# One gathered column in 96 of layer 0 fetched row by row by SyncE, with its row numbers loaded a group ahead

## The edit

Layer 0 gets a `SideRows` too: with a period of 24 groups, 15 columns (the last of groups 27, 51, ... 147 of the first list and 195, 219, ... 387 of the second) are not gathered by GpSimd but fetched by SyncE as 128 one-row DMAs each, 5 or 6 rows in each of 24 groups, ending four groups ahead of the use. The class is recut: `load` reads the registers of group g + 1's five or six rows, after the fetches of group g and ahead of the wait for the scan and the store of group g; `fetch` only issues. Layer 1 uses the same two calls, where before it loaded 16 registers every third group just ahead of the fetches. To make room, the node rows for the product beside the edges have one buffer in place of two, and their load moves by two groups.

```diff
-    def fetch(self, queue, engine, g, until_used):
+    def portion(self, g):
+        if g < 0:
+            return None
         i = max(k for k, start in enumerate(self.starts) if start <= g)
         after = g - self.starts[i]
...
+            return None
+        first, part = after // self.every * SIDE_LOAD, after % self.every
+        return i, first + SIDE_LOAD * part // self.every, first + SIDE_LOAD * (part + 1) // self.every
+
+    def load(self, queue, engine, g):
+        mine = self.portion(g)
+        if mine:
+            i, r0, r1 = mine
+            if g == self.starts[i]:
+                queue.wait_ge(self.numbers_landed[i % 2], (i // 2 + 1) * 16)
+            _, self.loaded = self.nc.values_load_multi_w_load_instructions(
+                self.numbers[0:1, i % 2, r0:r1], engines=(engine,), min_val=0, max_val=self.s.nodes - 1,
...
+    def fetch(self, queue, g, until_used):
+        mine = self.portion(g)
+        if mine:
+            i, r0, r1 = mine
+            if g == self.starts[i] and i >= 2:
                 until_used(queue, next(u for u, k in self.uses.items() if k == i - 2))
-        first, part = after // self.every * SIDE_LOAD, after % self.every
-        if part == 0:
-            _, self.loaded = self.nc.values_load_multi_w_load_instructions(
-                self.numbers[0:1, i % 2, first:first + SIDE_LOAD], engines=(engine,), min_val=0,
...
+            for r, number in zip(range(r0, r1), self.loaded):
+                queue.dma_start(self.rows[r:r + 1, i % 2, :], self.table[bass.ds(number, 1), :]
+                                ).then_inc(self.landed[i % 2], 16)
+        if g + 2 in self.starts[1:]:
+            self.take_numbers(queue, self.starts.index(g + 2))
...
+        gap = (first.groups, first.groups)
+        by_sync = SideRows(nc, ctx, semaphore, s, mem, "sync0", 3, 3, mem.h_dram, place_of, s.groups, gap)
+        sides = (by_sync,)
...
-                for j in range(J):
+                for j in range(J - any(g in side.uses for side in sides)):
                     pool.indirect_dma_start(rows[:, ch, j, :], None, mem.h_dram,
...
-                pe.wait_ge(landed[ch], (g // CH + 1) * (16 * J))
+                pe.wait_ge(landed[ch], gathers_until(sides, g) * 16)
                 reach(pe, hT_ready[k], g // 2)
+                source = [rows[:, ch, j, :] for j in range(J)]
+                for side in sides:
+                    if g in side.uses:
+                        source[J - 1] = side.wait_landed(pe, g)
                 for j in range(J):
-                    t = pe.transpose(turned[k][:, j, :], rows[:, ch, j, :], mem.ident)
+                    t = pe.transpose(turned[k][:, j, :], source[j], mem.ident)
...
             load_nodes(0)
+            by_sync.take_numbers(sp, 0)
+            by_sync.load(sp, mybir.EngineType.SP, 0)
             for g in range(s.groups):
                 ch, (edges, c) = g % CH, column_of(g)
+                if g == first.groups - 2:
+                    sp.wait_ge(index_made, 1)
+                by_sync.fetch(sp, g, until_turned)
+                by_sync.load(sp, mybir.EngineType.SP, g + 1)
                 sp.wait_ge(scanned, (g + 1) * J)
                 sp.dma_start(run_rows(mem.best_dram[edges.n][0:edges.rows, :], edges.columns)[:, c * H:(c + J) * H],
                              best[:, ch].rearrange("p j h -> p (j h)")).then_inc(stored[ch], 16)
-                for u, first_tile, tiles in unit_at(g, 0):
+                for u, first_tile, tiles in unit_at(g, 2):
...
             by_sync.take_numbers(sp, 0)
+            by_sync.load(sp, mybir.EngineType.SP, 0)
             for g in range(s.groups):
                 load(g // CH, g % CH, g < full_groups)
-                by_sync.fetch(sp, mybir.EngineType.SP, g, lambda eng, n: eng.wait_ge(z_ready[n % CH], n // CH + 1))
+                by_sync.fetch(sp, g, lambda eng, n: eng.wait_ge(z_ready[n % CH], n // CH + 1))
+                by_sync.load(sp, mybir.EngineType.SP, g + 1)
```

More of the change, by code:

```diff
@@ L850, in __init__ @@
                                             for x in ("landed", "numbers_landed"))
-        self.loaded = None
+        self.loaded = []
     def take_numbers(self, queue, i):
@@ L858, in take_numbers @@
                         ).then_inc(self.numbers_landed[i % 2], 16)
-    def fetch(self, queue, engine, g, until_used):
+    def portion(self, g):
+        if g < 0:
+            return None
         i = max(k for k, start in enumerate(self.starts) if start <= g)
         after = g - self.starts[i]
-        if i + 1 < len(self.starts) and g == self.starts[i + 1] - 1:
-            self.take_numbers(queue, i + 1)
         if after >= P // SIDE_LOAD * self.every:
[L867 to L870, removed]
-                until_used(queue, next(u for u, k in self.uses.items() if k == i - 2))
-        first, part = after // self.every * SIDE_LOAD, after % self.every
-        if part == 0:
-            _, self.loaded = self.nc.values_load_multi_w_load_instructions(
-                self.numbers[0:1, i % 2, first:first + SIDE_LOAD], engines=(engine,), min_val=0,
[L876 to L880, removed]
@@ new lines, in portion @@
+            return None
[9 more added lines that the diff above has]
+                self.numbers[0:1, i % 2, r0:r1], engines=(engine,), min_val=0, max_val=self.s.nodes - 1,
+                skip_runtime_bounds_check_because="a node's number, which the reference itself indexes with")
@@ L938, in sb, with column_of @@
             return ctx.enter_context(nc.sbuf_tensor("e0_" + name, shape, dt))
+        def column_of(g):
+            return (first, g * J) if g < first.groups else (second, (g - first.groups) * J)
         landed, h_turned, z_ready, stored = sems("landed"), sems("h_turned"), sems("z_ready", J), sems("stored")
@@ L946, in edges_of_layer0 @@
         hT = sb("hT", [P, 2, J, P])
-        node_h, node_hT = sb("node_h", [P, 2, 4, D]), sb("node_hT", [P, 4, P])
+        node_h, node_hT = sb("node_h", [P, 4, D]), sb("node_hT", [P, 4, P])
         h_loaded = sems("h_loaded", 2)
@@ L951, in edges_of_layer0, with place_of @@
         best = sb("best", [P, CH, J, H])
+        def place_of(g):
+            edges, c = column_of(g)
+            return edges.n, c
+        gap = (first.groups, first.groups)
+        by_sync = SideRows(nc, ctx, semaphore, s, mem, "sync0", 3, 3, mem.h_dram, place_of, s.groups, gap)
+        sides = (by_sync,)
         turned = [ctx.enter_context(nc.psum_tensor(f"e0_turned{k}", [P, J, P], F32)) for k in range(2)]
@@ L973, in edges_of_layer0 @@
         sorted_beside = group_of_portion(s, 2 + SORT_PORTIONS)
-        def column_of(g):
-            return (first, g * J) if g < first.groups else (second, (g - first.groups) * J)
         @block.gpsimd
@@ L1053, in _, with until_turned @@
             dve.tensor_copy(mem.final[1][:], best[:, (s.groups - 1) % CH, J - 1, :])
+        def until_turned(eng, g):
+            eng.wait_ge(h_turned[g % CH], g // CH + 1)
         @block.tensor
@@ L1084, in _ @@
                     for t in range(tiles):
-                        mm = pe.transpose(search.bank[:, t * P:(t + 1) * P], node_h[:, u % 2, t, :], mem.ident)
+                        mm = pe.transpose(search.bank[:, t * P:(t + 1) * P], node_h[:, t, :], mem.ident)
                     mm.then_inc(nodes_turned, 1)
@@ L1125, in load_nodes @@
                 first_tile, tiles = units[u]
-                reach(sp, nodes_turned, u - 1)
-                sp.dma_start(node_h[:, u % 2, 0:tiles],
+                reach(sp, nodes_turned, u)
+                sp.dma_start(node_h[:, 0:tiles],
                              mem.h_dram[first_tile * P:(first_tile + tiles) * P, :].rearrange("(t p) d -> p t d", p=P)
```

## What the kernel has to compute

```python
edge_index = jnp.stack([src, dst])
h = jnp.maximum(_layernorm(x, axis=-1), 0.0)
# layer 0: edge_src = src, edge_trg = dst
neighbors_repr = jax.nn.relu(h[edge_trg] @ fc_w + fc_b)               # 200000 x 512
agg = jnp.maximum(jax.ops.segment_max(neighbors_repr, edge_src, num_segments=n), 0.0)
x = x + jnp.concatenate([h, agg], axis=1) @ weights_matrix
h = jnp.maximum(_layernorm(x, axis=-1), 0.0)
# layer 1
msg = jax.nn.relu(jnp.concatenate([h[src], edge_attr], axis=-1) @ W_msg + b_msg)
mean_msg = segment_sum(msg, dst) / counts                              # 200000 x 128 in
u = _layernorm(jnp.concatenate([h, mean_msg], axis=-1) @ W_upd + b_upd) * gamma + beta
x = x + relu(u + h)
```

## Baseline

| | before |
|---|---|
| median of 3 runs | 4618.56 us (4612.52 to 4619.83) |
| the profiled execution | 4619.99 us, span 4618.2 us |
| TensorE (PE) busy | 3421.4 us (74%) |
| VectorE (DVE) busy | 2575.8 us (56%) |
| ScalarE (ACT) busy | 1213.0 us (26%) |
| GpSimd (POOL) busy | 3300.6 us (71%) |
| gathers of layer 0, line 987 | 1564, mean 973 ns |
| gathers of layer 1, line 1299 | 1548, mean 945 ns |
| one-row fetches of layer 1 by SyncE | 2048, 0.5 KB each |
| DMA, mean | 202 GB/s |

### Profiler output for the unedited kernel

One profiled execution on the slowest core, in us unless ns is written; L12 is line 12 of the kernel. 1 busy time (PEld: TensorE's weight loads), 2 busy tenths in 40 slices (PEclk: granted clock), 3 DMA queues, 4 the chain that ended last, 5 costly groups with the idle time before them and its releaser, 6 DMA issues. The chain is left out here.

```text
span 4618.2 us, 55762 instructions
## 1 busy us (share of the span) xinstructions
PE 3421.4 (74%) x14280; PEld 2068.0 (45%) x14280; DVE 2575.8 (56%) x5760; ACT 1213.0 (26%) x3313; POOL 3300.6 (71%) x3435
## 2 busy tenths in 40 slices
PE   1288888888898999999677666666666666666654
PEld 0144444444444444444565444444444444444443
DVE  8788887878666666666564333333333333333338
ACT  7211111111222222222364222222222222222224
POOL 0177777777777777777675777777777777777766
PEclk9999999999999999999898888888888888889875
DMA  4177777776777777777686555555555555555544
GB/s 129 55 253 254 268 257 252 269 261 252 260 262 265 262 265 265 263 263 260 212 246 186 163 163 159 159 162 158 163 157 163 161 159 158 163 159 161 160 119 138
DMA packets 377090, 933.10 MB, mean 202 GB/s; under 512 B 87166, under 2 KB 155558, under 8 KB 326728
## 3 DMA queue, kind: packets, MB, share of 16 engines
q1 hardware_dynamic: 199192, 562.76, 33.7%
q0 software_dynamic: 118784, 263.15, 21.5%
q10 hardware_dynamic: 58800, 103.64, 6.2%
HBM read 389.92 MB, written 539.28 MB: 201 GB/s over the span
## 5 line engine op out<-in xcount | busy, mean ns | idle before, releaser
L987 POOL DMA_INDIRECT e_rows<-h_dram,index x1564 | 1521.4, 973 | 666.9 <-issue 476.4
L1299 POOL DMA_INDIRECT e_rows<-message_dram,index x1548 | 1462.1, 945 | 500.0 <-issue 471.7
L1036 DVE SCALAR_TENSOR_TENSOR e_best<-e_best,mask,e_z 128x512 f32<-128x512 f32 x1564 | 1168.5, 747 | 520.1 <-PE e_z L1072 421.0
L1072 PE MATMUL e_z<-fc_w,e_hT 128*128 128x512 f32 x3128 | 1441.3, 602 | 0.6 <-DVE e_best L1036 0.6
L1406 DVE SCALAR_TENSOR_TENSOR e_total<-e_total,mask,e_message 128x128 f32<-128x128 f32 x1564 | 544.0, 348 | 1317.8 <-ACT e_message L1376 1260.8
L1346 PE MATMUL e_z<-e_rows,ident_wide 128*128 128x512 f32 x750 | 512.4, 771 | 620.2 <-DMA e_rows<-message_dram,index 619.6
L1072 PEld LDWEIGHTS e_z<-fc_w,e_hT 128*128 128x128 f32 x3128 | 572.3, 194 | 562.7 <-issue 480.9
L1108 ACT COPY e_hT<-e_turned 128x512 f32<-128x512 f32 x391 | 229.1, 586 | 1668.5 <-PE e_turned L1064 1645.8
L1349 PEld LDWEIGHTS e_z<-wm_attr,e_attrT 128*128 128x128 f32 x3128 | 512.8, 234 | 237.4 <-issue 237.4
L1376 ACT ACTIVATE e_message<-e_z 128x512 f32<-128x512 f32 x391 | 227.6, 582 | 1272.4 <-PE e_z L1349 1248.9
L1349 PE MATMUL e_z<-wm_attr,e_attrT 128*128 128x128 f32 x3128 | 509.3, 317 | 0.0
(11 more groups left out here) (184 smaller groups left out, 2293.1 us busy)
## 6 DMA issues: line engine op xcount, KB each, us to landing
best_dram<-e_best SPq DMA_DIRECT2D x391, 1024.0 KB
result_dram<-e_total ACTq DMA_DIRECT2D x391, 256.0 KB
e_attr<-in_edge_attr_dram SPq DMA_DIRECT2D x391, 224.0 KB
side_sync_rows<-message_dram SPq DMA_DIRECT2D x2048, 0.5 KB
e_rows<-h_dram,index POOLq DMA_INDIRECT x1564
e_rows<-message_dram,index POOLq DMA_INDIRECT x1548
e_attr<-in_edge_attr_dram SPq DMA_DIRECT2D x391, 30.0 KB
h_dram<-h SPq DMA_DIRECT2D x14, 448.0 KB
```

Source lines behind the costliest of these rows:

```text
L987: pool.indirect_dma_start(rows[:, ch, j, :], None, mem.h_dram, bass.IndirectOffsetOnAxis(mem.index[edges.n][:, c + j:c + j + 1], 0)).then_ ...
L1036: dve.scalar_tensor_tensor(best[:, ch, j, :], state, mem.mask[edges.n][:, c + j:c + j + 1], z[j][:], ALU.add, ALU.max).then_inc(scanned, 1)
L1072: pe.matmul(z[j][:], hT[:, k, j, :], mem.fc_w[:], start=True, stop=True).then_inc(z_ready[j], 1)
L1299: pool.indirect_dma_start(rows[:, ch, j, :], None, mem.message_dram, bass.IndirectOffsetOnAxis(mem.index[BY_DST][:, c:c + 1], 0)).then_inc ...
```

## On the chip

Change in run time: -0.32%.

| | before | after |
|---|---|---|
| median of 8 runs each | 4619.19 us (4612.52 to 4623.41) | 4604.61 us (4597.88 to 4608.69) |
| ratio, 95% interval | | 0.9968 [0.9957, 0.9979] |
| the profiled execution | 4619.99 us, span 4618.2 us | 4605.85 us, span 4604.1 us |

The kernel is 14.6 us faster; by the interval, 9.7 to 19.9 us. A gain in us given with an interval is the ratio, applied to the time of the kernel before; it can differ by a few us from the difference of the medians.

What follows compares the result with a forecast made beforehand. The prediction took GpSimd's gathers to pace layer 0; 15 fewer at 1.28 us take 19.2 us off 4618.6 us, with nothing counted for layer 1: 4599 us, 8 times in 10 between 4588 and 4612 us.

Steps and rivals of the forecast that it cites:

- GpSimd paces layer 0, and each gather taken away shortens it: Layer 0: GpSimd never waits for a buffer after its first gather; each of 1564 gathers costs 1.28 us of length.
- 15 gathers less, at 1.28 us each, give 19.2 us: Layer 0: taking 15 gathers, one in 24 groups, from GpSimd removes 19.2 us from the path that sets the end.
- SyncE has the time: Layer 0: SyncE can issue 1920 one-row fetches and load as many registers, having waited 1853.5 us for VectorE.
- The way to the slower side that was named: SyncE's loop outlasts a group, late stores stall VectorE: 0.1 us over 360 groups, 36 us, 4635 us; slower by over 0.2%: 0.11.
- Layer 1 was taken as proof: Layer 1: same load beside three attribute loads per group, yet SyncE still waited 409.6 us for TensorE, about 1 us per group.
- TensorE catches up within two groups, and the fetched rows are there in time: Layer 0: TensorE spares about 0.65 us per 5.2 us group beside the sort; last portion sent four groups before use, no wait.
- Layer 1's new order is worth nothing: Layer 1: only SyncE's order changes; GpSimd waited only 28.3 us beyond its issuing, so no gain was counted.

## Looking back

### Why the prediction was right, and its gain 4.6 us too large

**GpSimd paces layer 0, and each gather taken away shortens it: right, and the main cause.** The time fell by 14.6 us, from 4619.2 to 4604.6 us, and GpSimd's busy and issue time in layer 0 by 14.4 us (1997.8 to 1983.4 us), with no wait for a buffer before or after. With only the nine columns of the second list moved to SyncE, GpSimd's time fell by 11.0 us, where 9 x 1.249 = 11.2 us was to be expected, and the kernel was 11.6 us faster (6.0 to 16.6). With the 15 columns neither gathered nor fetched it was 19.4 us faster (12.0 to 27.3).

**15 gathers less, at 1.28 us each, give 19.2 us: this term was mis-sized.** 14.4 us of it came on GpSimd in the two traces; the interval of the times, 9.7 to 19.9 us, would by itself allow the 19.2 us. The price was a mean over the whole of layer 0, and it mixed two things. An undisturbed gather takes 0.944 us and 0.305 us of issue, 1.249 us; the rest of the 1.28 us is what the gathers beside the sort took beyond that, 44.7 us in all. This lengthening does not go with the gathers: the sort's operations are as many as before, and 154 gathers started while one of its minima or maxima ran, 156 before. That leaves 15 x 1.249 = 18.7 us. And the lengthening itself rose, from 44.7 to 48.6 us, which leaves about 15.

What lengthens a gather was shown by adding one VectorE operation per group where there was no sort. A minimum over 128 x 512 with both inputs in SBUF cost 8 of 329 gathers in 410 us (321 were made); the same operation with one input in PSUM cost none. The Trainium skill, page "SBUF — State Buffer", section "Who interferes with whom", says that a VectorE instruction with two SBUF inputs contends with a GpSimd instruction that reads SBUF, and that one with at most one SBUF input, outside some faster modes, does not. The two halves of that run agree, with a gather that reads its row numbers from SBUF: 0.11 us per operation, and nothing. It was the gathers that started while the operation ran that were lengthened: 45 of them by 9.2 us in all in the first half, and 45 not at all in the second.

Why the lengthening rose is partly settled. Over ten traces it was 41.6 to 46.9 us where SyncE fetched nothing beside the sort, and 46.3 to 51.8 us where it did. The fetches do not slow a gather by themselves: in every trace the 370 or more early gathers that met neither the sort nor other VectorE work than the scan had no lengthening, and a gather that started with 0.5 to 0.6 us of a sort operation left took 0.45 us longer with fetches and without. What changed is how early in such an operation the gathers started. Whether the fetches shift that, or chance did, is open. In the late stretch, 785 gathers fitted into 980 us with and without fetches: there they cost nothing.

**SyncE has the time: right, but with far less room than was thought.** Its wait for VectorE in layer 0 fell from 1853.5 to 224.3 us, one turn of its loop, read in the late stretch, took 4.98 us beside groups of about 5.0 us, and the stores went out up to 4.7 us late. The way to the slower side that was named, a loop longer than a group, was thus close: SyncE did fall behind, with its store more than 0.1 us after the scan in 269 of 391 groups, and the buffers of maxima absorbed it. Layer 1 was taken as proof that the same fetches and loads leave SyncE about 1 us per group. They were not the same loads: there one load brought 16 numbers every third group, the new order has one load of five or six in every group. A load of 16 took 1.23 us, one of five or six 1.33 us, so three times the loads cost nearly three times as much; counting the registers alone missed that.

**TensorE catches up within two groups, and the fetched rows are there in time: nothing speaks against it.** TensorE's waits for gathers in layer 0 did not grow (224.5 us before, 217.0 us after), no wait for fetched rows shows, and GpSimd never waited for TensorE.

**Layer 1's new order is worth nothing: right.** With layer 1's old order put back the kernel took 4605.3 us; with the new order alone, and all gathers of layer 0, it stood at 0.9996 [0.9986, 1.0005] of the kernel before. SyncE's wait there fell from 409.6 to 53.5 us and TensorE's wait for attributes rose from 13.3 to 56.8 us, all beside GpSimd's unchanged 1933 us.

### What to carry to other kernels

Where one engine issues without a pause, price what is taken from it by its undisturbed instructions, and not by the mean over the stage: time that another engine's work adds stays behind when the instruction goes. Where one engine's instructions are lengthened by another's, expect a few us of scatter from how the two fall together: in five traces with no fetch beside it, the same sort lengthened its gathers by 41.6 to 46.9 us. Before moving work to an engine that "waits 1800 us", divide its turn into issues and loads and set it beside the length of a group, and count the register loads, not the registers: three small loads cost SyncE 2.8 us more per three groups than one large one (3 x 1.33 against 1.23 us).

### What the runs showed of the hardware that was not expected

A gather that starts 0.09 us into a VectorE minimum with two SBUF inputs takes 1.41 us in place of 0.94 us; one that was already running when the minimum started is not lengthened (81 to 103 gathers in each of ten traces, at most 0.2 us in all per trace). The scan, which reads one input from PSUM, leaves it at 0.94 us. SyncE's register load takes 1.23 us for 16 numbers and 1.33 us for five or six (medians). In layer 1, three loads of five or six numbers in place of one of 16 took 409.6 - 53.5 = 356 us of SyncE's waiting away, 0.9 us per group, for the same number of registers. In three of the executions (with the added minimum, with the six columns left out, and with layer 1's order alone) an undisturbed gather took 0.947 us in place of 0.944 us (medians); the lengthening above is therefore taken against each trace's own mean.
